# Splitting the score and output steps of a state-space mixer kernel by TensorE array division, loading its replicated rows in four transfers, and reordering five engine queues

## The chip, the core and the metric

The kernel runs on one core of one Trainium2 chip. The metric is the device time of one execution in microseconds; the median of three runs of the kernel before is 1105.48 us. The engines are named as in the profile: PE (TensorE, matmuls), DVE (VectorE), ACT (ScalarE), POOL (GpSimd) and SP (SyncE, which here only issues transfers). Each works through its own queue in order, and they wait for each other through semaphores.

## The reference, cut to what matters

Input x has 8 sequences of 1024 tokens with 256 features. The output is `x + mixer(xn) + experts(xn)`, with `xn` the layer norm of x.

```python
def reference(x, ...):
    xn = layernorm(x)
    return x + mixer(xn) + experts(xn)

def mixer(x):                                  # 8 heads of 64, state of 32 complex numbers
    zxbcdt = x @ in_proj_w.T                   # z, xBC, dt
    xBC = silu(causal_conv4(xBC) + conv_b)     # x_ssm (512), B (64), C (64)
    theta = clip(theta_base + tanh(x @ w1) @ w2, -pi/2, pi/2)
    log_z = complex(-(lambda_base + eta * theta**2) * dt, theta * dt)
    # per head: state_t = exp(log_z_t) * state_(t-1) + B_t * x_t * dt;  y_t = real(C_t . state_t)
    y = scan(log_z, B, C, x_ssm * dt) + x_ssm * D
    g = y * silu(z)
    return (g * rsqrt(mean(g * g) + eps) * norm_w) @ out_proj_w.T

def experts(x):                                # 8 experts, each token goes to the best one
    probs = softmax(x @ router_w + router_b)
    return max(probs) * (x @ expert_w[argmax(probs)] + expert_b[argmax(probs)])
```

## The kernel before

All data are float32. A first part (the function `prepare`, up to about 224 us) does the layer norm, routing and expert products and leaves their results in device memory; the change does not touch it. The rest is `whole_mixer`. It goes over 32 *macros* of 256 tokens (MT), four to a sequence, each of two *tiles* of 128 tokens (`ch` 0 and 1). (A second version, `halved_mixer`, is only entered for data with strong decay; this input does not enter it.)

For a macro m the *front* steps make what the scan needs, and the *back* steps do the scan in matrix form:

- Front: PE projects (`front_x` for two macros at once, thus only for even m, in five column tiles `ct`; `front_z_a`, `front_z_b`; all line L876), makes theta (`front_theta`, L902) and turns x by transposes (`front_turn`, L932). ACT empties the accumulators (`front_x`, L1074 and L1075), makes silu, sine and exponential. DVE does the convolution (`front_conv`, L1304, fifteen steps of 128x512 for two macros, so every second macro has them), clip (L1311), angle, phase and decay scans (L1319, L1333, L1341), `front_waves` (L1353, L1356, L1360), the products with C and B (`front_cin` L1366 and L1367, `front_cin_sum`, `front_cown`, `front_cown_sum` L1386 and L1387), and `front_bup` (L1392, L1393).
- Replication: B and C of a macro are on 128 partitions in `xbc`. SP stores them to device memory (`bounce`, L775) and reads them back so that every partition has all four parts (`replicate`, L783, into the single buffer `rep`). ACT (`front_bpart`, L1158) and DVE (`front_cin`, `front_cown`) read `rep`. Four `stack_*` functions (L789, four transfers each) rearrange `grow`, `cin`, `bup` and `cown` for PE.
- Back, for each tile: `back_turn` (L944) transposes bup; `back_scores` makes the scores, first 8 products of `grow_s` with `cown_s` (L956), then 8 of `bup_s` with `cin_s` (L960); DVE's `back_mask` (L1400) reads them from the accumulator `bank_s`; `back_update` (L973) and `back_state` (L1411) carry the state; `back_y` adds 8 products with `att` (L985) and 8 with `state_in` (L989); `back_gate` (L1421) multiplies by the gate; `back_out` (L998) and `back_square_sum` (L1006) make the output and its norm; ACT's `back_ms` (L1188), POOL's `back_rms` (L1504, a power of 128x1) and ACT's `back_final` (L1195) finish it. POOL gathers the expert rows (`back_gather`, L1484), adds x (`back_add_x`, L1490) and the mixer's output (`back_add_o`, L1497) in transfers that accumulate, and SP stores the tile (`store`, L827).

The number of rows and columns of the array that a product uses is its array *division*; the profile writes it behind the names. Whole-array products are 128*128 (L876, L932, L944, L998, L1006); L956 is 64*128, L960 and L989 are 64*64, L973 and L985 are 128*64, and L902 is 49*128. The two products of a pair `e` sit on different halves of the array.

The order of the work is written out by hand. Each engine has a prologue and then a loop `for m in range(MACROS)` that calls the steps with different offsets (`front_x(m + 3, 0)` beside `back_y(m, 0)`), so that fronts run two to four macros ahead of backs. A step whose m lies outside 0 to 31 does nothing. Waits are inside the steps: for example `replicate(m)` waits until macro m - 1 has no more use for `rep`:

```python
def replicate(m):
    after(sp, s["bpart"], 2 * m)
    after(sp, s["cown"], 2 * m)
    sp.wait_ge(bc_out, 16 * (m + 1))
```

`back_gather(m, ch)` waits for the store of macro m - 2 (buffers go by m % 2) and for `back_scale` of the tile two before; `back_rms` waits for `back_ms`; `front_x` on ACT stands in ACT's queue among `back_final`, `back_scale` and others.

## Time and profile before

| what | value |
|---|---|
| median of 3 runs | 1105.48 us (1105.22 to 1111.55) |
| the profiled execution itself | 1113.84 us, span from first to last instruction 1112.0 us |
| busy, share of the span | PE 88%, DVE 83%, ACT 77%, POOL 34% |
| chain that ended last | PE 36%, DVE 14%, ACT 13%, DMA 6% of the span |

The profiled execution is 8.4 us over the median of the runs, so sums made from its rows are first compared with 1113.84 us. A row of the timeline gives the start and the length in microseconds, the engine, the line, the operation, output and inputs, the division or shape, and how many instructions were merged; what stands in brackets is the idle time before it and what ended it. Every float32 product has two records, so a step of 8 products shows as x16. Lengths of neighbours overlap a little because instructions are pipelined; the distance from one start to the next is what a step takes from its engine.

### The profile page before, as it was taken

How to read it: one execution, taken by the hardware profiler on the slowest of the kernel's cores; microseconds unless marked ns; L12 is line 12 of the kernel's file. 1: busy time of each engine (PE TensorE's matmuls, PEld its weight loads, DVE VectorE, ACT ScalarE, POOL GpSimd, SP SyncE). 2: the span in 40 equal slices, each digit the busy share in tenths (PEclk: the TensorE clock that was granted, in tenths of full speed). 3: DMA queues.
4: the chain of work that ended last, by engine and by line, in shares of the span. 5: the costliest groups of instructions: out<-in, count | busy, mean ns of one | idle time of the engine just before them, and what ended most of it. 6: DMA issues, size and time to landing. Idle time of an engine off the chain costs nothing.

```text
span 1112.0 us, 25153 instructions
## 1 busy us (share of the span) xinstructions
PE 978.6 (88%) x8702; PEld 804.4 (72%) x8702; DVE 927.2 (83%) x1485; ACT 854.2 (77%) x1772; POOL 383.0 (34%) x349
## 2 busy tenths in 40 slices
PE   4962789776999999999999999999999999999984
PEld 2532577554788888888887878787888888887874
DVE  5849632258989899999999999999999999999861
ACT  3954222148779898999899989889899998899972
POOL 1200777200043424333334243443423433334242
PEclk9985799976899999999999999999999999999997
DMA  7969466524447475656574756556576657474662
GB/s 243 323 229 391 141 206 198 152 68 138 121 132 197 130 203 142 201 137 196 148 200 135 204 149 170 168 150 185 156 192 164 189 137 205 140 203 122 176 181 55
DMA packets 136675, 193.99 MB, mean 174 GB/s; under 512 B 19582, under 2 KB 92719, under 8 KB 135136
## 3 DMA queue, kind: packets, MB, share of 16 engines
q1 hardware_dynamic: 101056, 146.69, 39.8%
q0 software_dynamic: 24960, 34.62, 17.1%
q10 hardware_dynamic: 10528, 11.01, 2.9%
q8 instruction: 72, 1.18, 0.4%
q14 instruction: 59, 0.48, 0.1%
HBM read 75.99 MB, written 40.63 MB: 105 GB/s over the span
## 4 chain that ended last, share of the span: by engine, by line
PE 36%; DVE 14%; ACT 13%; DMA 6%; issue 6%; SPq 4%; POOL 0%; ACTq 0%; POOLq 0%; DVEq 0%
PE ps L876 12%; DVE conv L1304 9%; DMA rep<-bc_d 5%; PE ps L956 4%; PE ps L989 3%; PE ps L985 3%; PE ps L998 3%; SPq L789 3%; PE ps L960 2%; PE ps L973 2%; PE ps L1006 2%; PE ps L902 2%; PE ps L932 2%; ACT bpart L1158 2%; PE ps L944 1%
## 5 line engine op out<-in xcount | busy, mean ns | idle before, releaser
L876 PE MATMUL ps<-xn_in,win 128*128 128x256 f32 x1152 | 276.7, 394 | 22.1 <-ACT conv L1075 13.6
L876 PEld LDWEIGHTS ps<-xn_in,win 128*128 128x128 f32 x1152 | 218.9, 195 | 64.1 <-ACT conv L1075 16.7
L1504 POOL TENSOR_TENSOR rms<-ms,cst 128x1 f32<-128x1 f32 x64 | 94.1, 1470 | 325.0 <-ACT ms L1188 325.0
L1304 DVE SCALAR_TENSOR_TENSOR conv<-x_pre,col,conv 128x512 f32<-128x512 f32 x240 | 161.9, 745 | 10.1 <-ACT conv L1075 10.1
L1484 POOL DMA_INDIRECT plus_tile<-expert_d,slot_of x64 | 88.8, 1387 | 217.7 <-DMA out<-plus_tile 213.2
L998 PE MATMUL ps<-wout,g 128*128 128x256 f32 x512 | 121.3, 380 | 0.8 <-DVE g L1421 0.8
L998 PEld LDWEIGHTS ps<-wout,g 128*128 128x128 f32 x512 | 93.4, 190 | 11.7 <-DVE g L1421 1.0
L1400 DVE TENSOR_TENSOR att<-ps,cst 128x1024 f32<-128x1024 f32 x64 | 77.7, 1214 | 24.1 <-PE ps L960 24.0
L531 POOL DMA_INDIRECT r_tiles<-xn_d,token_of x72 | 68.9, 957 | 71.5 <-POOLq L397 48.5
L1110 ACT ACTIVATE ps<-xbc,col 128x128 f32<-128x128 f32 x256 | 78.9, 358 | 2.6 <-DVE g L1421 2.6
L661 DVE TENSOR_TENSOR r_tiles<-ps,r_expw 128x256 f32<-128x256 f32 x72 | 25.5, 416 | 65.6 <-PE ps L549 65.6
L1074 ACT ACTIVATE x_pre<-ps 128x512 f32<-128x512 f32 x80 | 47.8, 598 | 38.8 <-PE ps L876 38.8
L583 ACT ACTIVATE r_tiles<-ps 128x1024 f32<-128x1024 f32 x18 | 18.4, 1024 | 76.2 <-PE ps L540 76.2
L985 PE MATMUL ps<-att,x_tok 128*64 128x128 f32 x1024 | 71.3, 283 | 4.5 <-DVE att L1400 4.5
L956 PE MATMUL ps<-cown_s,grow_s 64*128 64x128 f32 x1024 | 74.4, 285 | 0.4 <-DMA cown_s<-cown 0.4
L956 PEld LDWEIGHTS ps<-cown_s,grow_s 64*128 64x128 f32 x1024 | 62.1, 187 | 16.5 <-issue 16.5
L549 PE MATMUL ps<-r_expw,r_tiles 128*128 x288 | 69.1, 389 | 3.9 <-issue 3.9
L989 PE MATMUL ps<-cin_s,state_in 64*64 64x128 f32 x1024 | 70.9, 278 | 0.0
L1497 POOL DMA_DIRECT2D plus_tile<-o_tile x64 | 56.8, 888 | 36.1 <-ACT o_tile L1195 35.3
L1006 PEld LDWEIGHTS ps<-cst,gsq 128*128 128x128 f32 x512 | 64.7, 191 | 3.8
L549 PEld LDWEIGHTS ps<-r_expw,r_tiles 128*128 128x128 f32 x288 | 51.8, 191 | 18.1 <-issue 12.7
L985 PEld LDWEIGHTS ps<-att,x_tok 128*64 128x64 f32 x1024 | 57.3, 141 | 10.3 <-issue 10.3
(172 smaller groups left out, 2250.1 us busy)
## 6 DMA issues: line engine op xcount, KB each, us to landing
cin_s<-cin SPq DMA_DIRECT2D x128, 129.0 KB, 3.2
rep<-bc_d SPq DMA_DIRECT2D x64, 256.0 KB, 5.0
grow_s<-grow SPq DMA_DIRECT2D x128, 128.0 KB, 2.6
cown_s<-cown SPq DMA_DIRECT2D x128, 128.0 KB, 2.1
bup_s<-bup SPq DMA_DIRECT2D x128, 128.0 KB, 2.2
expert_d<-r_tiles ACTq DMA_DIRECT2D x18, 512.0 KB, 3.4
xn_d<-r_tokens SPq DMA_DIRECT2D x16, 512.0 KB, 4.5
xnT_d<-r_turned SPq DMA_DIRECT2D x4, 2048.0 KB, 24.2
```

Source lines behind the costliest of these rows:

```text
L549: last = nc.tensor.matmul(e_Y[b][:, t // 2, (t % 2) * D_MODEL:(t % 2 + 1) * D_MODEL], e_xT[b][:, kt, t * P:(t + 1) * P], w8[:, bass.ds(e + ...
L876: last = nc.tensor.matmul(dst, win[:, kt, n * P:(n + 1) * P], xn_in[b][:, kt, :], start=(kt == 0), stop=(kt == KT - 1))
L956: nc.tensor.matmul(bank_s[:, e, q * P:(q + 1) * P], grow_s[b][both(e), place(q), here], cown_s[b][both(e), place(q), here], start=True, st ...
L985: nc.tensor.matmul(bank_y[both(e), q * P:(q + 1) * P], x_tok[b][:, ch, own], att[ch][:, e * PAIRS + q, :], start=False, stop=False, skip_g ...
L989: last = nc.tensor.matmul(bank_y[both(e), q * P:(q + 1) * P], state_in[ch][both(e), place(q), :], cin_s[b][both(e), place(q), here], start ...
L998: nc.tensor.matmul(bank_o[:, 0:D_MODEL], g[ch][:, q, :], wout[:, q, :], start=(q == 0), stop=(q == PAIRS - 1))
L1006: last = nc.tensor.matmul(bank_o[:, D_MODEL:D_MODEL + 1], gsq[:, q, :], k("ones")[:, 0:1], start=(q == 0), stop=(q == PAIRS - 1))
L1110: last = nc.scalar.activation(bank_y[:, q * P:(q + 1) * P], xbc[m % XBC_BUFS][:, q, ch * P:(ch + 1) * P], ACT.Copy, scale=c("D", q))
L1304: nc.vector.scalar_tensor_tensor(conv[:, ct, :], x_pre[:, ct, tap:tap + PT], c("conv_w", ct * D_CONV + tap), conv[:, ct, :], ALU.mult, ALU ...
L1400: nc.vector.tensor_tensor(att[ch][:, :, :], bank_s[:, :, :].rearrange("p e (h t) -> p (e h) t", h=4), k("causal")[:, None, :].broadcast_to ...
L1484: pool.indirect_dma_start(plus_tile[m % 2][ch][:, :], None, expert_d, bass.IndirectOffsetOnAxis(ap=slot_of[:, t:t + 1], axis=0)).then_inc( ...
L1504: nc.gpsimd.tensor_tensor(rms[ch][:, :], ms[ch][:, :], k("minushalf")[:, 0:1], ALU.pow).then_inc(s["rmsd"], 1)
```

## The change

1. `back_scores` becomes two steps: `back_own` (the 64*128 products, waits for `grow_s` and `cown_s`) and `back_cross` (the 64*64 products, waits for `cin_s` and `bup_s`). Each of them adds to `scored`, so the counts that others wait for double. `back_y` becomes `back_y_att` and `back_y_state`.
2. The scratch `bc_d` is 128 rows of 256 numbers in the layout of `xbc`; `replicate` issues four transfers of 32 partitions (rows of 1 KB) instead of two of 64 partitions (rows of 4 KB).
3. The prologue and loop of every queue are written in another order. `load_dt` and `front_lamdt` get one more wait each.

The steps of a macro are the same before and after on PE, DVE, ACT and POOL; SP issues two transfers more for each macro. (`halved_mixer` reads the new layout of `bc_d` too.)

```diff
-        bc_d = scratch("bc_d", (NBLK, 4, MT))
+        bc_d = scratch("bc_d", (P, MT))
...
                 def load_dt(m):
                     after(sp, s["lamdt"], m - 1)
+                    after(sp, s["angle"], m - 1)
...
                     for e in range(2):
-                        sp.dma_start(rep[e * HEADDIM:(e + 1) * HEADDIM, :, :].rearrange("p n t -> p (n t)"),
-                                     bc_d.rearrange("k n t -> k (n t)")[:, None, :].broadcast_to([NBLK, 2, 4 * MT])).then_inc(s["repd"], 16)
+                        for half in range(2):
+                            sp.dma_start(rep[e * HEADDIM + half:(e + 1) * HEADDIM:2, :, :], bc_d.rearrange("(n k) t -> k n t", n=4)).then_inc(s["repd"], 16)
...
              def sync_mixer(sp):
...
                 for m in range(MACROS):
-                    load_dt(m + 4)
-                    load_hidden(m + 4)
-                    bounce(m + 3)
-                    stack_cin(m + 2)
+                    stack_cown(m + 2)
                     stack_bup(m + 2)
+                    replicate(m + 3)
                     store(m, 0)
-                    stack_cown(m + 2)
-                    replicate(m + 3)
                     store(m, 1)
+                    load_hidden(m + 5)
                     load_xn(m + 6)
+                    load_dt(m + 5)
                     stack_grow(m + 3)
+                    bounce(m + 4)
+                    stack_cin(m + 3)
...
-                def back_scores(m, ch):
+                def back_own(m, ch):
...
-                    for landed in (grow_landed, cin_landed, bup_landed, cown_landed):
+                    for landed in (grow_landed, cown_landed):
...
+                def back_cross(m, ch):
+                    b, t = m % 2, m * TPM + ch
                     first, second = slice(ch * P, ch * P + CH), slice(ch * P + CH, (ch + 1) * P)
+                    for landed in (cin_landed, bup_landed):
+                        pe.wait_ge(landed[b], STACK * (m // 2 + 1))
...
                 def back_mask(m, ch):
-                    dve.wait_ge(s["scored"], 2 * t + 2)
+                    dve.wait_ge(s["scored"], 4 * t + 4)
...
             def vector_mixer(dve):
...
                 for m in range(MACROS):
-                    front_cown_sum(m + 1)
+                    front_cown_sum(m + 2)
+                    front_conv(m + 4, 0, 6)
...
             def gpsimd_mixer(pool):
...
                 for m in range(MACROS):
-                    back_gather(m + 3, 0)
-                    back_add_x(m + 2, 0)
+                    back_add_o(m + 3, 1)
+                    back_rms(m + 4, 0)
```

On PE, this is the second half of a macro without convolution (a short macro) and the scores of the next one, before. In the names, `ps` is an accumulator, `x_tok` and `b_tok` are turned x and bup, `xn_in` and `win` the projection.

```order
L902 MATMUL ps<-hidden,wl2s 128x256 x2
L973 MATMUL ps<-x_tok,b_tok 64x64 x8
L985 MATMUL ps<-att,x_tok 64x128 x8
L989 MATMUL ps<-cin_s,state_in 64x128 x8
L876 MATMUL ps<-xn_in,win 128x256 x8
L944 MATMUL ps<-cst,bup_s 128x128 x4
L998 MATMUL ps<-wout,g 128x256 x4
L956 MATMUL ps<-cown_s,grow_s 128x128 x8
L960 MATMUL ps<-cin_s,bup_s 64x64 x8
L973 MATMUL ps<-x_tok,b_tok 64x64 x8
```

The same stretch of PE's queue in the changed kernel, from the scores of tile 1 on:

```order
L960 MATMUL ps<-cown_s,grow_s 128x128 x8
L906 MATMUL ps<-hidden,wl2s 128x256 x2
L972 MATMUL ps<-cin_s,bup_s 64x64 x8
L1016 MATMUL ps<-wout,g 128x256 x4
L1024 MATMUL ps<-cst,gsq 128x1 x4
L880 MATMUL ps<-xn_in,win 128x256 x4
L985 MATMUL ps<-x_tok,b_tok 64x64 x8
L996 MATMUL ps<-att,x_tok 64x128 x8
L1007 MATMUL ps<-cin_s,state_in 64x128 x8
L880 MATMUL ps<-xn_in,win 128x256 x4
L936 MATMUL ps<-cst,xbc 128x128 x4
L1016 MATMUL ps<-wout,g 128x256 x4
```

Theta (L902, now L906) moved between the two score steps, and of the two gate projections (L876 x8, now L880 x4 twice) one moved ahead of the update (L973, now L985), so that one instead of both stands between the output products of tile 1 (L998, now L1016) and the state products before them (L989, now L1007).

On POOL, this is one macro before, from the norm of tile 0 to the next macro's. `plus_tile` is the tile that is stored, `x_loaded` and `o_stored` count the added x and the stores that have landed.

```order
L1504 TENSOR_TENSOR rms<-ms,cst 128x1 [waits final,meansq]
L1484 DMA plus_tile<-expert_d,slot_of 128x256 [waits xplus,o_stored0]
L1490 DMA plus_tile<-x 128x256 [waits xplus] x2
L1484 DMA plus_tile<-expert_d,slot_of 128x256 [waits xplus,o_stored1]
L1504 TENSOR_TENSOR rms<-ms,cst 128x1 [waits final,meansq]
L1497 DMA plus_tile<-o_tile 128x256 [waits x_loaded0,final]
L1497 DMA plus_tile<-o_tile 128x256 [waits x_loaded1,final]
```

And the same on POOL in the changed kernel:

```order
L1574 TENSOR_TENSOR rms<-ms,cst 128x1 [waits final,meansq]
L1554 DMA plus_tile<-expert_d,slot_of 128x256 [waits xplus,o_stored0]
L1560 DMA plus_tile<-x 128x256 [waits xplus]
L1554 DMA plus_tile<-expert_d,slot_of 128x256 [waits xplus,o_stored1]
L1567 DMA plus_tile<-o_tile 128x256 [waits x_loaded0,final]
L1574 TENSOR_TENSOR rms<-ms,cst 128x1 [waits final,meansq]
L1560 DMA plus_tile<-x 128x256 [waits xplus]
L1567 DMA plus_tile<-o_tile 128x256 [waits x_loaded1,final]
```

The adding of the output of tile 0 moved ahead of the norm of tile 1, and one of the two added x behind it.

## Rows read from the trace of the kernel before

**Rows 1.** The page, its first line.
```profile
span 1112.0 us, 25153 instructions
```

**Rows 2.** Busy time by stage: stretch, its length, then busy us (instructions) of each engine, clock.
```profile
223.00:288.00 65.00, 46.53 (x186) 34.86 (x188) 48.21 (x70) 44.91 (x79) 2.00 (x3) 0.71 0.30 93
288.00:1072.00 784.00, 753.84 (x7483) 640.87 (x7480) 750.52 (x1026) 712.03 (x1509) 284.27 (x240) 0.99 0.61 168
1072.00:1112.00 40.00, 22.44 (x278) 19.29 (x277) 9.47 (x13) 11.49 (x31) 11.45 (x14) 0.85 0.39 94
```

**Rows 3.** Waits of DVE from 288 to 1072: total us, times, longest.
```profile
DVE att L1400 <- PE ps L960: 17.2, 15, 2.2
DVE frac L1346 <- ACT frac L1125: 9.3, 14, 0.7
DVE epos L1353 <- ACT epos L1143: 4.2, 10, 0.6
DVE g L1421 <- PE ps L989: 4.1, 17, 0.6
```

**Rows 4.** Timeline of PE, around the end of a short macro.
```profile
610.07 1.89 PE L998 MATMUL ps<-wout,g 128*128 128x256 f32 x8
611.80 0.95 PE L1006 MATMUL ps<-cst,gsq 128*128 128x1 f32 x8
...
617.18 3.72 PE L876 MATMUL ps<-xn_in,win 128*128 128x256 f32 x16
...
621.18 1.89 PE L998 MATMUL ps<-wout,g 128*128 128x256 f32 x8
623.00 1.16 PE L956 MATMUL ps<-cown_s,grow_s 64*128 64x128 f32 x16
624.09 0.68 PE L960 MATMUL ps<-cin_s,bup_s 64*64 64x64 f32 x16
```

**Rows 5.** Timeline of DVE: start and end of that macro, and one row later.
```profile
603.57 1.20 DVE L1400 TENSOR_TENSOR att<-ps,cst 128x1024 f32<-128x1024 f32 x1
...
618.21 0.66 DVE L1421 TENSOR_TENSOR g<-ps,z_gate 128x512 f32<-128x512 f32 x1
...
619.88 0.69 DVE L1353 TENSOR_TENSOR epos<-epos,dt_in 128x512 f32<-128x512 f32 x1 [0.40 <-ACT epos L1143]
620.57 1.23 DVE L1356 TENSOR_TENSOR wave<-trig,eneg 128x1024 f32<-128x1024 f32 x1
621.71 1.22 DVE L1360 TENSOR_TENSOR grow<-trig,epos 128x1024 f32<-128x1024 f32 x1
622.85 1.39 DVE L1333 TENSOR_TENSOR_SCAN angle<-cst,frac,angle 128x256 f32<-128x256 f32 x2
625.13 1.22 DVE L1400 TENSOR_TENSOR att<-ps,cst 128x1024 f32<-128x1024 f32 x1 [0.89 <-PE ps L960]
...
645.16 0.42 DVE L1411 TENSOR_TENSOR state_in<-ps,cin_s 128x256 f32<-128x256 f32 x1
```

**Rows 6.** Timeline of SP, the same macro.
```profile
615.66 2.39 SPq L789 DMA_DIRECT2D cown_s<-cown  x4
618.16 1.20 SPq L783 DMA_DIRECT2D rep<-bc_d  x2
```

**Rows 7.** Transfers from 288 to 1072: count, KB each, median us from issue to landing.
```profile
rep<-bc_d SPq DMA_DIRECT2D x60, 256.0 KB, 5.0
...
out<-plus_tile SPq DMA_DIRECT2D x58, 128.0 KB, 3.4
...
dt_in<-dtT_d SPq DMA_DIRECT2D x112, 64.0 KB, 2.8
```

**Rows 8.** Timeline of POOL.
```profile
624.60 1.07 POOL L1484 DMA_INDIRECT plus_tile<-expert_d,slot_of  x1 [4.15 <-DMA out<-plus_tile]
...
641.05 4.62 POOL L1504 TENSOR_TENSOR rms<-ms,cst 128x1 f32<-128x1 f32 x1 [9.26 <-ACT ms L1188]
```

**Rows 9.** Waits of ACT from 288 to 1072, the longest.
```profile
ACT o_tile L1195 <- POOL rms L1504: 30.3, 12, 2.7
```

More of the change, by code:

```diff
@@ L793, in stack_grow @@
                     b = m % 2
-                    after(sp, s["scored"], 4 * (m - 1))
+                    after(sp, s["scored"], 8 * (m - 1))
                     sp.wait_ge(s["grown"], m + 1)
@@ L800, in stack_cin @@
                     b = m % 2
-                    after(sp, s["scored"], 4 * (m - 1))
+                    after(sp, s["scored"], 8 * (m - 1))
                     after(sp, s["yout"], TPM * (m - 1))
@@ L810, in stack_bup @@
                     b = m % 2
-                    after(sp, s["scored"], 4 * (m - 1))
+                    after(sp, s["scored"], 8 * (m - 1))
                     after(sp, s["bturned"], TPM * (m - 1))
@@ L818, in stack_cown @@
                     b = m % 2
-                    after(sp, s["scored"], 4 * (m - 1))
+                    after(sp, s["scored"], 8 * (m - 1))
                     sp.wait_ge(s["cown"], 2 * (m + 1))
@@ L955, in back_scores @@
                         for e in range(2):
-                            nc.tensor.matmul(bank_s[:, e, q * P:(q + 1) * P], grow_s[b][both(e), place(q), here], cown_s[b][both(e), place(q), here], start=True, stop=True)
+                            last = nc.tensor.matmul(bank_s[:, e, q * P:(q + 1) * P], grow_s[b][both(e), place(q), here], cown_s[b][both(e), place(q), here], start=True, stop=True)
+                            if q == PAIRS - 1:
+                                last.then_inc(s["scored"], 1)
+                @macro
+                def back_cross(m, ch):
+                    b, t = m % 2, m * TPM + ch
                     first, second = slice(ch * P, ch * P + CH), slice(ch * P + CH, (ch + 1) * P)
+                    for landed in (cin_landed, bup_landed):
+                        pe.wait_ge(landed[b], STACK * (m // 2 + 1))
                     for q in range(PAIRS):
@@ new lines, in tensor_mixer @@
+                front_theta(3)
+                back_own(0, 1)
+                back_y_att(0, 0)
+                back_y_state(0, 0)
+                back_cross(0, 1)
+                front_turn(1, 1)
+                front_z_a(2)
+                back_out(0, 0)
+                back_square_sum(0, 0)
+                back_update(0, 1)
+                back_y_att(0, 1)
+                back_y_state(0, 1)
+                back_own(1, 0)
+                back_cross(1, 0)
+                back_turn(1, 0)
@@ new lines, in tensor_mixer @@
+                front_z_b(2)
+                back_out(0, 1)
+                back_square_sum(0, 1)
+                back_turn(1, 1)
+                for m in range(MACROS):
+                    back_update(m + 1, 0)
+                    back_y_att(m + 1, 0)
+                    back_y_state(m + 1, 0)
+                    front_x(m + 4, 0)
+                    front_x(m + 4, 1)
+                    front_x(m + 4, 2)
+                    front_x(m + 4, 3)
+                    front_turn(m + 2, 0)
+                    back_own(m + 1, 1)
+                    front_theta(m + 4)
+                    back_cross(m + 1, 1)
+                    front_x(m + 4, 4)
+                    back_out(m + 1, 0)
+                    back_square_sum(m + 1, 0)
+                    front_z_a(m + 3)
+                    back_update(m + 1, 1)
+                    back_y_att(m + 1, 1)
+                    back_y_state(m + 1, 1)
+                    front_z_b(m + 3)
+                    front_turn(m + 2, 1)
+                    back_out(m + 1, 1)
+                    back_own(m + 2, 0)
+                    back_cross(m + 2, 0)
+                    back_turn(m + 2, 0)
+                    back_square_sum(m + 1, 1)
+                    back_turn(m + 2, 1)
@@ new lines, in vector_mixer @@
+                front_cin(1)
+                front_cin_sum(1)
+                back_mask(0, 0)
+                front_cown(1)
+                front_lamdt(2)
+                front_cown_sum(1)
+                back_state(0, 0)
+                back_gate(0, 0)
+                front_bup(1)
+                front_decay(2)
+                back_mask(0, 1)
+                front_frac(2)
+                front_clip(3)
+                front_angle(3)
+                back_state(0, 1)
+                back_gate(0, 1)
```

282 lines of the change are left out of this document (148 added, 134 removed).

## The prediction

> **What bounds the kernel now.** I read the busy time by stage first. The span is 1112.0 us [rows 1]. The mixer has three stages: a lead-in to 288 us, thirty macros from 288 to 1072 us, and a tail [rows 2]. The middle is 784 us long; DVE is busy for 750.52 us of it and PE for 753.84 us, at a granted clock of 0.99, ACT for 712.03 us [rows 2]. So DVE and PE share the bound: a pair of macros (a short one and one with the fifteen convolution steps, which I call long) takes 784 / 15 = 52.3 us, of which DVE works 50.0. DVE's work is not changed, so in the middle the change can win at most the 33.5 us in which DVE stands idle, 2.23 us per pair.
>
> Then the waits of DVE, to see where those 33.5 us are. They sum to 34.8 us: 17.2 of scores that come late from PE, 9.3 and 4.2 of late results of ACT, 4.1 of late output products [rows 3]. No transfer is among them. Half of the prize lies in one edge: DVE's mask waits for the scores.
>
> Then the timelines of the end of a short macro, PE beside DVE, to see why scores are late. DVE's gate of tile 1 starts at 618.21 and the next mask at 625.13, after 0.89 us of waiting [rows 5]. In the same stretch PE runs both gate projections (617.18, 3.72 us), a transpose, the output products (621.18) and then the scores, which end at about 624.7 [rows 4]. DVE had the epos wait of 0.40 too [rows 5]. So PE, not DVE, sets the start of the next macro there, while DVE has 6.92 - 0.40 - 0.89 = 5.63 us of work between gate and mask.
>
> **The change part by part.**
>
> Divisions. Output products take 1.73 us to the next step when that has the same division (610.07 to 611.80) and 1.82 when it is the 64*128 scores (621.18 to 623.00) [rows 4]: a change of division costs 0.09 us of PE. Counted in the queue, with the 49 rows of theta taken as the 64-row division, a pair has 27 changes before and 24 after: theta now stands beside the 64*128 scores, while the split of scores and state products adds none. That is 3 x 0.09 = 0.28 us of PE per pair, 4 us in fifteen pairs. It is worth nothing where PE waits for DVE, so it is no term of its own; it lowers PE's work to about 50 us per pair, the same as DVE's.
>
> The order of PE. One gate projection (half of 3.72, 1.8 us) leaves the stretch between the state products and the scores. From the gate of tile 1 PE then needs the output products (1.82), the 64*128 scores (1.09) and the 64*64 scores (0.6): 3.5 us, about 4.1 counted from the gate's start, as the gate takes 0.58 itself. DVE has gate, phase, state and waves in that time: 0.6 + 1.3 + 0.4 + 0.69 + 1.14 + 1.14 = 5.3 us [rows 4, 5]. So the scores should be there some 1.1 us before the mask, where they are now 0.89 late. I take the 17.2 us of that wait down to 4.
>
> The order of DVE and ACT. The two waits for ACT (frac 9.3, epos 4.2) go where ACT is early enough. Epos now has gate, phase and state between it and the decay scan that exp needs, some 2.3 us more cover than its 0.4 us wait [rows 5]; rounding stands a whole stretch ahead of frac. I take the 13.5 us down to 6. ACT also lost 30.3 us to POOL's norm, up to 2.7 at once [rows 9]. The norm at 641.05 took 4.62 us, while DVE ran convolution steps and sums on two inputs from SBUF, and it ended at 645.67, half a microsecond after DVE's state step, which reads the accumulator, had begun at 645.16 [rows 5, 8]. In the new order clip, which reads the accumulator too, comes 1.8 us after the mask of tile 1 in a long macro, so the norm of tile 0 should be held for less. That cover keeps ACT's gain; what it costs when it is missed is the second rival.
>
> Adding up: DVE's idle time in the middle goes from 33.5 to about 4 + 6 + 3.5 = 13.5 us, or 0.9 us per pair. Gain 20 us.
>
> Replicate. Before it is issued 618.16 - 603.57 = 14.6 us into a short macro, behind the 2.4 us of issuing cown [rows 5, 6]. Now bup is stacked between. The DVE steps in front of the end of bup are the ten that stood in front of the end of cown, so bup is ready where cown was, cown goes out earlier, and replicate is issued at 14.6 us again. It takes four issues of 0.6 us instead of two [rows 6], and the last leaves 1.85 us after the first. Bounds for landing: 2.8 us, as for 64 KB in rows of 1 KB that are read from device memory for all partitions, or 5.0 us as now [rows 7]. That is 4.7 to 6.9 us from the first issue, against 5.6 now. I take 5.1, near the rows of 1 KB, as size and source are the same. The reader is DVE's first product with C at about 1.1 us into the next macro, 20.2 + 1.1 = 21.3 us: 14.6 + 5.1 = 19.7 is hidden by 1.6 us, 14.6 + 6.9 = 21.5 is late by 0.2, 3 us in fifteen pairs; each further microsecond costs 15. An earlier landing wins nothing, as no product waits for it now [rows 3]. The Trainium skill says in DMA: Bandwidth & Descriptors, under Rules for kernel authors, that two transfers to disjoint partition halves run one after the other on the same engines, so that one should be used. By that rule the four bring nothing and the upper bound holds, 3 us instead of nothing; the trace cannot decide it, as no pair of such transfers stands beside a single one.
>
> SP's two further issues per macro are 1.2 us; they push back the stores, and behind those hidden, xn and dt, which the next macros need some 10 us later. Lead-in and tail: the first gate projection is now emptied later by ACT, and DVE does the products of macro 1 before the first mask. The lead-in has 65 - 48.21 = 16.8 us of idle DVE and the tail 30.5 [rows 2]. I see no step that removes them and take 0, with 5 us either way.
>
> **Sum.** 1113.84 - 20 = 1093.8 us for an execution like the profiled one. That one is 8.4 us over the median of the runs; the same gain from 1105.48 gives 1085.5, forecast 1086.
>
> **The rivals.**
>
> First, the waits only move. PE and DVE both have 50 us of work in a pair; PE stands in two chains, and turn steps wait for ACT's copies. If DVE keeps 1.5 to 2.2 us of idle time per pair, the gain is 0 to 0.7 x 15 = 11 us: 1095 to 1105. For it: both engines are 96% busy now [rows 2], so a slip of a few tenths on either is passed on. Against it: the largest wait has a stated cause, which the order takes away. This is also the case where the changed divisions do what they say but PE was not what DVE waited for.
>
> Second, slower: the norm of tile 1 on POOL. In the new queue it stands behind gather, added x, gather and added output, and the first gather waits for a store that SP now issues after replicate, 17 us into a short macro. With 3.4 us to landing [rows 7] and four POOL steps of about 1.05 us [rows 8] the norm starts 24.7 us after the mask, 4.5 us into the long macro. DVE's gate of tile 0 reads the accumulator at about 4.9 to 5.5, and lets it through. The gather at 624.60 had to wait 4.15 us for its store [rows 8]. If stores land 1 us later than the median, the norm comes after the gate, and DVE then runs products, sums and ten convolution steps on SBUF alone. ACT's final and, behind it, the second column tile for that same convolution wait. DVE then stands still at its second convolution step until norm, final and copy are done, 2.3 to 2.7 us (the longest wait of ACT now [rows 9]). Idle time per pair becomes 0.9 + 2.5 = 3.4 us against 2.23: +1.17 x 15 = 17 us, 1122 us. The case decides from a norm that begins later than 5.5 us into a long macro. The Trainium skill, GPSIMD Engine Reference, Specifications, says that GpSimd shares its SBUF interfaces with VectorE and contends with instructions that have two SBUF inputs; the 4.62 us norm agrees.
>
> **How the numbers follow.** Forecast (DVE keeps about 0.9 us of idle time per pair): chance 0.57, 1086 us, its own range 1070 to 1094. Waits only move: 0.28, 1095 to 1105. Norm held behind the convolution: 0.15, 1117 to 1128. The lower end is the forecast with nearly all idle time gone, 33.5 us, less the lead-in's doubt: 1070. The upper end takes in the lower edge of the second rival: 1118. A measurement of this kernel tells about 1% (11 us) from no change. Faster by more than that (under 1094.4): 0.57; within: 0.28; slower (over 1116.5): 0.15.
>
> **What would show it right or wrong.** Right: in the profile after, the wait of the mask (now L1452) for the scores (L972) falls from 17.2 to under 6 us, DVE's idle time in the middle is near 13 us, a pair takes about 51 us, and output products followed by scores still show 1.82 us. Replicate lands under 4 us after each issue and no product with C waits for it. Wrong in size: those waits appear under other names (gate L1473, conv, state L1463) with the same sum. Wrong in sign: norms (L1574) of over 4 us that begin just after a gate, ACT's final (L1239) waiting for them, and DVE idle inside its convolution.

## The result, and the profile after

The changed kernel takes 1081.87 us (median of 10 executions, 1081.27 to 1087.33) beside 1107.32 us for the kernel before on the same chip: a ratio of 0.9764, 95% interval 0.9738 to 0.979. The profiled execution took 1082.72 us, 31.1 less than the one of before.

First the page's first line and the busy time by stage; the stages are cut at the same places of the work, and the columns are those of [rows 2].

```profile
span 1080.9 us, 25314 instructions
```

```profile
223.00:288.00 65.00, 43.76 (x176) 33.47 (x176) 50.55 (x72) 43.77 (x76) 4.19 (x5) 0.77 0.31 97
288.00:1043.00 755.00, 744.12 (x7490) 632.86 (x7489) 744.94 (x1024) 718.49 (x1513) 277.13 (x239) 1.00 0.61 175
1043.00:1080.90 37.90, 22.28 (x278) 19.20 (x276) 8.84 (x13) 11.48 (x30) 11.37 (x14) 0.86 0.40 92
```

Against [rows 2] the middle is 755 us long instead of 784, and DVE stands idle for 755 - 744.94 = 10.1 us of it instead of 33.5. DVE's idle time in the lead-in goes from 16.8 to 14.5 us, in the tail from 30.5 to 29.1. The time comes out of the middle: 29.0 of the 31.1 us, and 2.1 out of the tail. Of the 29.0 us, 23.4 are idle time of DVE and 5.6 are its busy time, which the prediction took as unchanged. The lead-in holds 2.3 us more of it than before; for the rest the instruction counts (1026 and 1024) show no step that is gone.

Where DVE's idle time was, and where it is now: the waits of DVE from 288 to 1043 (total us, times, longest), beside [rows 3].

```profile
DVE att L1452 <- PE ps L972: 6.2, 15, 1.3
DVE g L1473 <- PE ps L1007: 2.1, 4, 1.3
DVE epos L1405 <- ACT epos L1187: 0.5, 1, 0.5
DVE state_in L1463 <- PE ps L985: 0.4, 1, 0.4
```

The mask's wait for the scores fell by 11.0 us, frac's is gone (9.3), epos fell by 3.7, the gate by 2.0: 26.0 us. ACT's wait for POOL's norm fell from 30.3 [rows 9] to 2.8, in the same view of ACT:

```profile
ACT o_tile L1239 <- POOL rms L1574: 2.8, 12, 0.3
```

The timeline of DVE around one pair of macros, with the masks that begin it, its second macro and the next pair, and the two gates:

```profile
590.40 1.22 DVE L1452 TENSOR_TENSOR att<-ps,cst 128x1024 f32<-128x1024 f32 x1
...
605.32 0.68 DVE L1473 TENSOR_TENSOR g<-ps,z_gate 128x512 f32<-128x512 f32 x1
...
610.80 1.22 DVE L1452 TENSOR_TENSOR att<-ps,cst 128x1024 f32<-128x1024 f32 x1 [0.31 <-PE ps L972]
...
615.89 0.69 DVE L1473 TENSOR_TENSOR g<-ps,z_gate 128x512 f32<-128x512 f32 x1
...
640.78 1.23 DVE L1452 TENSOR_TENSOR att<-ps,cst 128x1024 f32<-128x1024 f32 x1
```

A pair is read as the time between two such masks: 640.78 - 590.40 = 50.38 us here. Below, "a pair" is the mean over the second to fourteenth of a profile, without the first, which still fills, and the last, which drains. It is 50.45 us here and 52.27 in the kernel before. Since executions and chips differ by up to 1% in all and most pairs of one profile lie within 0.2 us of each other, the pair is the finer measure in what follows.

PE around the end of the short macro, beside [rows 4]:

```profile
604.76 1.99 PE L880 MATMUL ps<-xn_in,win 128*128 128x256 f32 x8
...
607.03 1.89 PE L1016 MATMUL ps<-wout,g 128*128 128x256 f32 x8
608.85 1.16 PE L960 MATMUL ps<-cown_s,grow_s 64*128 64x128 f32 x16
609.94 0.68 PE L972 MATMUL ps<-cin_s,bup_s 64*64 64x64 f32 x16
```

One gate projection stands there now (604.76), the scores end at about 610.5 and the mask has waited 0.31 us. Output products still take 1.82 us to scores of another division (607.03 to 608.85); to a step of the same division they take 1.72 us (from 627.80).

Norms on POOL, the first of tile 0 and the others of tile 1, and the copies of the middle (count, KB, median us to landing), beside [rows 7, 8]:

```profile
601.27 2.19 POOL L1574 TENSOR_TENSOR rms<-ms,cst 128x1 f32<-128x1 f32 x1 [2.29 <-ACT ms L1232]
...
615.78 0.99 POOL L1574 TENSOR_TENSOR rms<-ms,cst 128x1 f32<-128x1 f32 x1
...
897.99 1.00 POOL L1574 TENSOR_TENSOR rms<-ms,cst 128x1 f32<-128x1 f32 x1
```

```profile
rep<-bc_d SPq DMA_DIRECT2D x120, 128.0 KB, 2.8
```

The longest norm of the changed kernel takes 2.22 us. But the one at 615.78, in a long macro, starts 0.11 us before DVE's gate at 615.89, and the one at 897.99, in a short macro, 0.04 us after its gate:

```profile
897.95 0.68 DVE L1473 TENSOR_TENSOR g<-ps,z_gate 128x512 f32<-128x512 f32 x1
```

Late norms of that kind became the main thread of the experiments.

### The profile page after: what moved, and what is told of

It is laid out like the page before. It is cut to its first block, busy times and chain, and to the rows that moved or that the text cites. A ratio compares the mean times of both kernels' runs of the same rounds, so it can differ in the third digit from the quotient of the medians.

```text
span 1080.9 us, 25314 instructions
## 1 busy us (share of the span) xinstructions
PE 965.6 (89%) x8702; PEld 795.0 (74%) x8702; DVE 923.3 (85%) x1485; ACT 859.4 (80%) x1773; POOL 378.2 (35%) x349
## 4 chain that ended last, share of the span: by engine, by line
issue 20%; PE 18%; DVE 17%; ACT 9%; POOL 8%; SPq 4%; DMA 2%; DVEq 0%; POOLq 0%; ACTq 0%
PE ps L880 7%; DVE conv L1355 5%; SPq L789 2%; POOL rms L1574 2%; PE ps L1016 2%; POOL plus_tile L1567 2%; POOL plus_tile L1554 2%; POOL plus_tile L1560 2%; PE ps L960 2%; PE ps L1007 2%; PE ps L996 1%; SPq L784 1%; DVE prod L1431 1%; ACT xbc L1145 1%; DVE prod L1432 1%
## 5 line engine op out<-in xcount | busy, mean ns | idle before, releaser
L880 PE MATMUL ps<-xn_in,win 128*128 128x256 f32 x1152 | 278.5, 393 | 13.9 <-DVE theta L1362 6.8
L880 PEld LDWEIGHTS ps<-xn_in,win 128*128 128x128 f32 x1152 | 214.6, 193 | 51.5 <-issue 13.6
L1554 POOL DMA_INDIRECT plus_tile<-expert_d,slot_of x64 | 107.5, 1679 | 217.9 <-DMA out<-plus_tile 207.0
L1574 POOL TENSOR_TENSOR rms<-ms,cst 128x1 f32<-128x1 f32 x64 | 77.2, 1206 | 218.5 <-ACT ms L1232 218.4
L1016 PE MATMUL ps<-wout,g 128*128 128x256 f32 x512 | 123.0, 383 | 1.7 <-DVE g L1473 1.0
L1016 PEld LDWEIGHTS ps<-wout,g 128*128 128x128 f32 x512 | 93.4, 190 | 14.4 <-DVE g L1473 1.5
L1560 POOL DMA_DIRECT2D plus_tile<-x x64 | 60.8, 954 | 108.8 <-ACT plus_tile L1225 108.8
L1118 ACT ACTIVATE x_pre<-ps 128x512 f32<-128x512 f32 x80 | 47.7, 597 | 30.5 <-PE ps L880 28.5
L1567 POOL DMA_DIRECT2D plus_tile<-o_tile x64 | 68.8, 1075 | 6.9 <-DMA plus_tile<-x 6.1
L1007 PE MATMUL ps<-cin_s,state_in 64*64 64x128 f32 x1024 | 69.8, 275 | 0.0
L996 PE MATMUL ps<-att,x_tok 128*64 128x128 f32 x1024 | 67.0, 273 | 0.5 <-DVE att L1452 0.5
```

Of the source, the lines that this page charges most:

```text
L880: last = nc.tensor.matmul(dst, win[:, kt, n * P:(n + 1) * P], xn_in[b][:, kt, :], start=(kt == 0), stop=(kt == KT - 1))
L1007: last = nc.tensor.matmul(bank_y[both(e), q * P:(q + 1) * P], state_in[ch][both(e), place(q), :], cin_s[b][both(e), place(q), here], start ...
L1016: nc.tensor.matmul(bank_o[:, 0:D_MODEL], g[ch][:, q, :], wout[:, q, :], start=(q == 0), stop=(q == PAIRS - 1))
L1554: pool.indirect_dma_start(plus_tile[m % 2][ch][:, :], None, expert_d, bass.IndirectOffsetOnAxis(ap=slot_of[:, t:t + 1], axis=0)).then_inc( ...
L1560: pool.dma_start(plus_tile[m % 2][ch][:, :], x[t * P:(t + 1) * P, :], accum_op=ALU.add).then_inc(x_loaded[ch], 16)
L1567: pool.dma_start(plus_tile[m % 2][ch][:, :], o_tile[ch][:, :], accum_op=ALU.add).then_inc(o_added[ch], 16)
```

## The experiments

Ratios are to the kernel before, run on the same chip; its own median was 1107 to 1116 us from one chip to the next. A norm that takes over 4 us, where an undisturbed one takes 0.56, is called held.

| run | edit | ratio, 95% interval | pair, us | norms over 4 us |
|---|---|---|---|---|
| before | | 1 | 52.27 | 11 |
| changed | | 0.9764, 0.9738 to 0.979 | 50.45 | 0 |
| e1 | form of replicate alone | 0.9999, 0.9981 to 1.0016 | 52.65 | 14 |
| e2 | changed, old replicate | 0.9739, 0.9716 to 0.9762 | 50.44 | 1 |
| e3 | changed, 4 divisions more | 0.9762, 0.9729 to 0.9795 | 50.82 | 0 |
| e4 | changed, gate projections together | 0.9888, 0.9848 to 0.9929 | 52.08, median 50.72 | 4 |
| e5 | e4, norm earlier | 0.9767, 0.9736 to 0.9798 | 50.68 | 0 |
| e6, e9 | changed, norm after the gate | 1.0511 and 1.051 (1.0468 to 1.0552) | about 58 with a held norm | 11 in e9 |
| e7 | before, gate projection first | 1.0883, 1.0847 to 1.092 | 58.55 | 12 |
| e8 | changed, copy earlier | 0.9772, 0.9738 to 0.9805 | 50.40 | 0 |
| e10 | changed, DVE's queue of before | 1.1276, 1.1215 to 1.1337 | 60.48 | 5 |
| e11 | only DVE's and SP's queues changed | 1.0431, 1.0399 to 1.0463 | 54.56 | 0 |
| e12 | changed, e2 + e8 + earlier norm | 0.9726, 0.9703 to 0.9749 | 50.40 | 0 |

**e1 and e2, the form of the transfer.** e1 has the loops of the kernel before on all engines and the changed kernel's replicate; e2 the opposite:

```diff
-                        for half in range(2):
-                            sp.dma_start(rep[e * HEADDIM + half:(e + 1) * HEADDIM:2, :, :], bc_d.rearrange("(n k) t -> k n t", n=4)).then_inc(s["repd"], 16)
+                        sp.dma_start(rep[e * HEADDIM:(e + 1) * HEADDIM, :, :].rearrange("p n t -> p (n t)"),
+                                     bc_d.rearrange("k n t -> k (n t)")[:, None, :].broadcast_to([NBLK, 2, 4 * MT])).then_inc(s["repd"], 16)
```

> The replicate's new form with the queues of before: replicate in four transfers of 1 KB rows, the scores counted in four steps of a tile, and every engine's queue in the order of before. Theory (the order of the queues wins the 25.5 us, the form of the transfer wins nothing): within 4 us of the kernel before, 1103 to 1111 us, with the copy landing in about 2.8 us instead of 5.0 and the mask's wait for scores still 15 to 20 us in the middle stage. Rival (the earlier landing is what wins, 2.2 us in each of 30 macros, as the copy stands in the chain of before with 5 per cent): 1097 us or less.

> The changed kernel with the replicate of before: two transfers of 4 KB rows. Theory: the landing comes 2.2 us later less the 1.2 us of two issues saved, and is hidden; the same time within 3 us, 1079 to 1085 us. Rival (the form wins): 1095 us or more, with DVE's first product with C waiting for the copy.

The transfers of e1 from 288 to 1072 us:

```profile
rep<-bc_d SPq DMA_DIRECT2D x120, 128.0 KB, 4.4
```

and of e2 from 288 to 1043:

```profile
rep<-bc_d SPq DMA_DIRECT2D x60, 256.0 KB, 3.8
```

The form alone changes nothing clear of noise, and taking it back costs nothing that can be seen: the pair stays at 50.44 us. (e1's pair of 52.65 us is longer than the 52.27 before, with 14 long norms instead of 11. e2 had one long norm, of 5.14 us, in its last pair, which the mean leaves out: 47.63 us instead of 40.76.) e1's landing was expected at 2.8 us and came at 4.4. The landing fell from 5.0 [rows 7] to 3.8 us with the new order alone, to 4.4 with the new form alone and to 2.8 with both. In the changed kernel SP issues the four at 605.35, 606.03, 606.70 and 607.34, so the last lands 2.0 + 2.8 = 4.8 us after the first issue; with two it is 0.6 + 3.8 = 4.4. e1's waits of DVE include 1.5 us for the copy, in 2 of 30 macros, and e2's none.

**e3, the divisions.** In the changed kernel, with four changes more in a pair:

```diff
-                    front_turn(m + 2, 0)
                     back_own(m + 1, 1)
-                    front_theta(m + 4)
+                    front_turn(m + 2, 0)
                     back_cross(m + 1, 1)
                     front_x(m + 4, 4)
+                    front_theta(m + 4)
                     back_out(m + 1, 0)
```

> The changed kernel with a transpose between the 64*128 and the 64*64 scores of tile 1 and theta behind the last input projection: four changes of the array's division more in a pair, the same work. Theory: a change costs 0.09 us, so 0.37 us a pair and 5.6 us in all if PE sets the pace throughout, less where it doesn't: 1083 to 1088 us. Rival (the fewer divisions are what wins, 25.5 us for three): 1107 us or more.

The pair went from 50.45 to 50.82 us: 0.37, as four times 0.09. Over 15 pairs that is 5.6 us; the ratio, 0.9762, does not show it, as its interval of 0.6% is about as wide. Steps also changed places, and what that alone does is in the same 0.37. So the changes of division come out at the price that the trace gave, and here in full, but they are not what won 25 us.

**e4, the gate projection.** The first gate projection back beside the second one:

```diff
-                    front_z_a(m + 3)
                     back_update(m + 1, 1)
                     back_y_att(m + 1, 1)
                     back_y_state(m + 1, 1)
+                    front_z_a(m + 3)
                     front_z_b(m + 3)
```

> The changed kernel with both gate projections back between the state products of tile 1 and the scores, as before. Theory (this one projection is what made the scores late): the scores come up to 1.8 us later in each macro, the mask's wait goes from 6 us to 30 us or more, and the time to 1095 to 1115 us. Rival (PE is full in any order, and only the sum of its work counts): the earlier gate takes back what the scores lose, within 4 us of the changed kernel, 1078 to 1086 us.

Neither holds; the median, 1104.82 us, lies in the theory's range, but not by its reason. Most pairs take 50.6 to 50.7 us, 0.2 more than in the changed kernel, where the theory wanted 0.9 or more. But four pairs take 55.2, 57.3, 57.8 and, at the end, 46.1 us where the changed kernel takes 40.8. Four norms of 5.1 us stand in those four pairs. One of them, in e4's timelines of POOL, DVE, ACT and PE:

```profile
801.24 5.12 POOL L1574 TENSOR_TENSOR rms<-ms,cst 128x1 f32<-128x1 f32 x1
```

```profile
801.16 0.71 DVE L1473 TENSOR_TENSOR g<-ps,z_gate 128x512 f32<-128x512 f32 x1
...
805.83 1.25 DVE L1452 TENSOR_TENSOR att<-ps,cst 128x1024 f32<-128x1024 f32 x1
...
816.11 0.69 DVE L1473 TENSOR_TENSOR g<-ps,z_gate 128x512 f32<-128x512 f32 x1 [3.60 <-PE ps L1007]
...
823.75 1.23 DVE L1452 TENSOR_TENSOR att<-ps,cst 128x1024 f32<-128x1024 f32 x1 [2.40 <-PE ps L972]
```

```profile
806.39 0.47 ACT L1239 ACTIVATE o_tile<-ps,rms 128x256 f32<-128x256 f32 x1 [4.68 <-POOL rms L1574]
```

```profile
807.01 3.75 PE L1016 MATMUL ps<-wout,g 128*128 128x256 f32 x8 [3.69 <-ACT o_tile L1239]
810.55 1.71 PE L1024 MATMUL ps<-cst,gsq 128*128 128x1 f32 x8
```

and e4's busy time in three stretches (PE first, the granted clock in the third column from the end):

```profile
796.00:806.00 10.00, 7.29 (x102) 6.02 (x100) 10.00 (x14) 5.71 (x15) 9.70 (x5) 0.94 0.69 196
806.00:815.00 9.00, 7.99 (x50) 6.96 (x50) 5.34 (x8) 7.64 (x19) 2.66 (x4) 0.50 0.66 192
815.00:824.00 9.00, 9.00 (x83) 7.69 (x81) 5.49 (x8) 8.00 (x14) 4.99 (x4) 1.00 0.58 146
```

The norm begins 0.08 us after DVE's gate, and lasts until half a microsecond after the next mask has begun; between the two DVE works on SBUF alone. ACT's final waits for it 4.68 us, PE's output products wait for final, because they reuse the bank that it reads, and PE stands idle for 3.69 us. Then PE runs at a granted clock of 0.50, the 1.2 GHz level: output products take 3.54 us to the next step instead of 1.7 to 1.8. DVE loses 3.60 + 2.40 us at PE's late products. Seven more norms of e4 start 0.03 to 0.07 us after their gate, and pass in about 1.0 us, as that of the changed kernel at 897.99: started at the same point, a norm may be held or not. Nor do the four held ones cost the same. Behind the first (543.34) PE idles 3.63 us and is back at a clock of 1.00 from 553 on, and the pair is 4.6 us longer; behind the one above the clock is still 0.75 from 812 to 818, and the pair is 6.7 us longer.

**e5, the same with an earlier norm.** e4 with one more line moved, on POOL:

```diff
                     back_add_x(m + 4, 1)
+                    back_rms(m + 4, 1)
                     back_gather(m + 5, 1)
                     back_add_o(m + 4, 0)
-                    back_rms(m + 4, 1)
```

> Gate projections beside one another as in the run before (there a pair took 50.67 us as a rule, against 50.45 in the changed kernel, and three pairs 4.6 to 7.3 us more), and POOL's norm of tile 1 moved ahead of the second gather, two DMA steps earlier. Theory (each of the three long pairs is a norm of 5.1 us, begun just as DVE's gate ended and held until the mask; ACT's final, PE's output products and PE's clock follow it): no norm over 2.5 us, all pairs 50.5 to 50.9 us, the clock 1.00 throughout the middle, ratio to the kernel before 0.976 to 0.982. Rival (the late scores themselves stall DVE, and the norm only follows): three or so long pairs remain, ratio 0.986 to 0.992.

No norm is held, all pairs take 50.6 to 50.75 us, the ratio is 0.9767. So the long pairs of e4 came from the norm, and the gate projection's place by itself is worth 0.2 us of a pair.

**e6 and e9, the norm made late.** The changed kernel with a wait added:

```diff
                     back_add_o(m + 4, 0)
+                    if 0 <= m + 4 < MACROS - 1:
+                        pool.wait_ge(s["gated"], TPM * (m + 5) + 1)
                     back_rms(m + 4, 1)
```

> The changed kernel with a wait added: POOL's norm of tile 1 starts only when DVE's gate of tile 0 of the next macro is done, the same work. Theory of the second rival of the prediction, with its price as the gate run showed it: the norm is held until the next mask, 4 to 5 us in a short macro and about 10 us in a long one, PE's output products wait for ACT's final, PE's clock falls to 0.50 for a stretch, and each held norm costs 4 to 7 us: 8 to 14 us a pair, ratio to the kernel before 1.08 to 1.17. The prediction's own price (2.5 us a pair, at DVE's convolution): ratio 1.00 to 1.02. Rival (a held norm is hidden behind other work): ratio 0.975 to 0.980.

> The kernel of the late norm once more, for a trace of its usual time (1164 to 1172 us, 5.1 per cent over the kernel before, while the one profiled took 2.3 times that). Theory, with the price of that ratio: 1.0511 less 0.977 is 82 us, 5.5 us a pair; in the trace the norm of a long macro lasts about 10 us, from DVE's gate to its mask, PE's output products and x projections wait for ACT behind it, and PE's clock is 0.50 for some of each pair. Rival (the added wait itself, through POOL's DMA steps and the stores, makes the macro longer): norms under 5 us, and the long waits at stores and gathers.

Both gave 5.1% over the kernel before, 7.5 points over the changed one: less than e6's theory (8 to 17%) and more than the prediction's own price (0 to 2%). The execution of e6 that left a trace took 2677 us where the others took 1164 to 1172, for a reason that was not found, so the trace is read in e9. Its norms on POOL, in a short and in a long macro, and the first PE step that waits:

```profile
664.23 4.42 POOL L1574 TENSOR_TENSOR rms<-ms,cst 128x1 f32<-128x1 f32 x1 [3.74 <-DVE g L1473]
...
692.48 1.47 POOL L1574 TENSOR_TENSOR rms<-ms,cst 128x1 f32<-128x1 f32 x1 [9.23 <-DVE g L1473]
```

```profile
669.30 3.75 PE L1016 MATMUL ps<-wout,g 128*128 128x256 f32 x8 [3.65 <-ACT o_tile L1239]
```

Its busy time after that (clock 0.51):

```profile
668.00:678.00 10.00, 8.70 (x24) 6.89 (x24) 5.61 (x9) 8.35 (x19) 2.96 (x4) 0.51 0.66 198
```

The chain is e4's, in each pair whose norm is held. The first two such pairs take 55.3 us, 4.9 more than in the changed kernel, and from the seventh on a pair takes 58.0 to 58.2 us, 7.6 more, for one held norm each. After the first held norm the clock is 0.72 from 500 to 506 us and 1.00 behind that; after that of the seventh pair it is 0.51 from 610 to 616 and 0.64 to 622. One earlier pair, whose late norms were not held, took 53.2 us, so some of the cost can be the added wait's own. In size the theory held per norm, or nearly; in place it did not: the norm of the long macro, expected at 10 us, ran through DVE's second product in 1.47 us and cost little. Why it got through there is open.

**e7, the gate projection in the kernel before.**

```diff
                     front_x(m + 3, 4)
+                    front_z_a(m + 2)
                     back_update(m, 1)
                     back_y(m, 1)
-                    front_z_a(m + 2)
                     front_z_b(m + 2)
```

> The kernel before with one edit: the first gate projection stands ahead of the state's update of tile 1, so that 1.8 us of PE leave the stretch between the state products and the scores. The prediction's step: the mask's wait falls from 17 us to 4 to 6 us, a pair from 52.4 to 51.5 us, ratio to the kernel before 0.985 to 0.990. What the gate run suggests instead (the same move is worth 0.2 us of a pair): a pair of 52.1 to 52.4 us, ratio 0.995 to 1.000, and the wait turns up at the gate.

Both expectations failed by far: 8.8% slower. The trace of e7, by POOL, ACT, PE and DVE, in the long macro:

```profile
617.02 4.61 POOL L1504 TENSOR_TENSOR rms<-ms,cst 128x1 f32<-128x1 f32 x1 [8.99 <-ACT ms L1188]
```

```profile
621.66 0.47 ACT L1195 ACTIVATE o_tile<-ps,rms 128x256 f32<-128x256 f32 x1 [2.69 <-POOL rms L1504]
```

```profile
623.83 2.63 PE L876 MATMUL ps<-xn_in,win 128*128 128x256 f32 x8 [3.72 <-ACT conv L1075]
```

```profile
627.57 0.42 DVE L1411 TENSOR_TENSOR state_in<-ps,zero_dec 128x256 f32<-128x256 f32 x1 [6.36 <-PE ps L973]
```

The kernel before has this held norm too [rows 8]. There PE waits 1.2 us for ACT's copies behind it (the rows are shown further down), here 3.7. The moved projection needs the bank that those copies empty, and the update behind it is what DVE's state step needs: a move that is worth 0.2 us in the changed kernel brings the norm onto the path in the kernel before.

**e8, the one wait that PE has left.** On ACT of the changed kernel:

```diff
                     back_reseed(m + 2, 0)
+                    front_round(m + 4)
+                    back_b(m + 2, 0)
                     back_seed(m + 2, 0)
-                    back_b(m + 2, 0)
-                    front_round(m + 4)
                     front_z(m + 3, 1)
```

> The changed kernel with ACT's copy of the first turned B tile, and the rounding, ahead of ACT's seed of the output accumulator. Theory (PE sets the pace of the changed kernel, and its one wait in a pair, 0.70 us for this copy in a long macro, counts in full): the wait is gone, a pair takes 49.8 to 50.0 us instead of 50.45, ratio to the kernel before 0.968 to 0.973. Rival (DVE sets the pace too, or the products wait for the later seed): a pair of 50.3 us or more, ratio 0.976 or more.

The theory failed: the pair is 50.40 us. In thirteen pairs PE's wait for that copy went from 8.4 to 4.3 us, so it was halved and did not go away, and DVE was busy for 650.54 us of those 655.50 (third number of e8's busy time):

```profile
338.50:994.00 655.50, 651.16 (x6455) 550.61 (x6453) 650.54 (x898) 623.51 (x1314) 232.88 (x207) 1.00 0.60 175
```

That is 50.0 us of a pair's 50.4, so DVE's own work leaves less than 0.4 us to win.

**e10 and e11, queues exchanged whole.** e10 has DVE's prologue and loop of the kernel before in the changed kernel, e11 those of PE, ACT and POOL (the split steps each standing where the one step stood):

```diff
                 for m in range(MACROS):
-                    back_mask(m + 1, 0)
-                    front_cin(m + 2)
...
+                    back_mask(m, 0)
+                    back_state(m, 0)
+                    front_cin(m + 1)
...
```

> The changed kernel with DVE's queue of before, all other queues as changed. Theory (the waits of DVE for ACT, 13 us in the kernel before, went by DVE's own order, as phase stands between decay and the waves and rounding a stretch ahead of frac): waits for frac or epos are back, 0.5 us or more a pair, and the ratio to the kernel before is 0.985 or more, over 1 if the other queues wait for DVE's steps in the changed order. Rival (PE's and ACT's order alone made the 1.9 us of a pair): ratio 0.974 to 0.980.

> The queues of DVE and SP as changed, those of PE, ACT and POOL as before. Theory (the gain is made by queues that fit one another, no queue has a share of its own): no faster than the kernel before, ratio 0.995 to 1.10, with DVE waiting for ACT or PE in new places. Rival (DVE's order has its share alone, 0.9 us of a pair, the waits for frac and epos): ratio 0.985 to 0.990.

Both are slower than the kernel before. In e10 frac does not wait, against the theory; DVE waits for PE (338 to 990 us, about eleven pairs), and ACT waits 56.4 us for DVE's scan of lambda:

```profile
DVE att L1452 <- PE ps L972: 52.2, 17, 5.0
DVE state_in L1463 <- PE ps L985: 42.2, 13, 6.3
```

In e11, same stretch, about twelve pairs, it is DVE that waits for ACT's rounding:

```profile
DVE frac L1370 <- ACT frac L1148: 38.9, 12, 3.3
```

DVE's queue has no share of the gain that can be had without the others; the queues of PE, ACT and POOL were not exchanged one by one. A gain by queue can't be read from such exchanges.

**e12, three edits together.** The diffs of e2, e8 and the POOL line of e5.

> The changed kernel with three edits at once: the replicate in two transfers of 4 KB rows, POOL's norm of tile 1 ahead of the second gather, and ACT's copy and rounding ahead of the seed. Theory (DVE works 50.1 us of each 50.4 us pair, so little is left): pairs of 50.3 to 50.5 us, no norm over 2.5 us, ratio 0.972 to 0.977, not to be told from the changed kernel's 0.9764. Rival (the three free something together): a pair under 50.2 us, ratio under 0.970.

The pairs take 50.40 us and the ratio is 0.9726. Its interval overlaps the changed kernel's, so it is not shown to be better.

## Why the prediction came out as it did

The time was 1081.9 us against 1086 forecast, inside the forecast's own range. That it came so close is in part luck, as the largest term went mostly by another cause than the one stated. By its own steps:

**The bound and the prize** held. DVE's 33.5 us were the most to be won; 10.1 are left where 13.5 were forecast, and DVE's work of 50.0 to 50.1 us is now the floor of a pair of 50.4.

**The order of PE: the time was about right, the cause was not.** The step said that one gate projection less takes the mask's wait from 17.2 to 4 us; it fell to 6.2, a gain of 11.0. But put back without a held norm (e5) that projection costs 0.2 us a pair, about 3 of the 11 us. The estimate that scores come 1.1 us ahead of the mask failed as well: it began PE's time with the output products, while the other gate projection and a transpose (604.76 to 607.03, 2.27 us) still stand in front of them and end 1.7 us after the gate's start. The scores are 0.31 us late.

What made scores late in the steady pairs of the kernel before was mostly the held norm. Its own trace shows it, once pairs are told apart. The norm of tile 0 in the long macro took 4.61 or 4.62 us in eleven pairs, and 0.82 in three. In all fourteen it began 6.81 us after DVE's mask of tile 1, in the same convolution steps, so they differ in the norm and not in what came before it. Two such rows of POOL in the kernel before:

```profile
485.14 0.82 POOL L1504 TENSOR_TENSOR rms<-ms,cst 128x1 f32<-128x1 f32 x1 [9.26 <-ACT ms L1188]
```

```profile
536.30 4.61 POOL L1504 TENSOR_TENSOR rms<-ms,cst 128x1 f32<-128x1 f32 x1 [8.94 <-ACT ms L1188]
```

Behind each of the eleven, ACT's final waits 2.7 us for the norm, ACT's copies behind final are late, and PE's gate projections wait for the bank that those copies empty. Behind the three short ones they don't wait. PE behind the norm of 485.14 and behind that of 536.30:

```profile
490.68 3.72 PE L876 MATMUL ps<-xn_in,win 128*128 128x256 f32 x16
```

```profile
543.12 3.72 PE L876 MATMUL ps<-xn_in,win 128*128 128x256 f32 x16 [1.21 <-ACT conv L1075]
```

and PE's waits from 288 to 1072, a view that the prediction did not draw on:

```profile
PE ps L876 <- ACT conv L1075: 13.3, 11, 1.2
...
PE ps L902 <- DMA hidden<-hiddenT_d: 0.8, 1, 0.8
```

The pairs that follow the three short norms (from 500.03, 865.35 and 916.51) take 51.05, 51.16 and 51.70 us. Of the other ten, nine take 52.25 to 52.50 and one, whose mask waits 2.2 us, 54.11. DVE's waits in the kernel before, in the pair from 865.35 to 916.51:

```profile
DVE frac L1346 <- ACT frac L1125: 0.7, 1, 0.7
DVE g L1421 <- PE ps L989: 0.2, 1, 0.2
```

and in the pair from 708.33 to 760.73:

```profile
DVE att L1400 <- PE ps L960: 0.7, 1, 0.7
...
DVE epos L1353 <- ACT epos L1143: 0.4, 1, 0.4
```

With both gate projections in the old place, the mask and epos do not wait in the first two pairs behind a short norm. In the third the mask waits 0.7 us, after PE's theta waited 0.75 us for the transfer of `hidden`, the only such wait in the middle. So of 52.4 - 50.45 = 1.9 us, some 1.2 or 1.3 go with the held norm, and 0.7 is frac's wait. e1, in the old order, had the norm held in all fourteen long macros and 14 such waits of PE (17.2 us); its steady pairs take 52.2 to 52.8 us but for two of 53.9 and 54.1. This is read from traces and not from an edit: the kernel before with only its norm freed was not run.

**The order of DVE and ACT** was under-sized: 13.5 us were taken down to 6, and 0.5 is left. Which move took frac's 9.3 us away is not shown; with DVE's old queue (e10) they did not come back. The step named the norm, but only as ACT's gain, with a cover that clip ends. The cover came out as said: the norm of 601.27 lasts until 603.46, half a microsecond after this clip began, and ACT's wait for norms fell by 27.5 us.

```profile
602.95 0.68 DVE L1362 TENSOR_SCALAR theta<-ps 128x512 f32<-128x512 f32 x1
```

What the step left out is where those waits of ACT went: by way of PE's gate projections into the mask's and epos' waits, which it priced under other causes.

**The divisions** came out at 0.09 us each, and were wrongly left out of the sum. In the changed kernel PE's busy time and waits fill the middle, so e3's four count in full, 0.37 us; by that price, an estimate, the three removed are worth 0.28 us a pair, 4 us of time that the new order would otherwise need.

**Replicate** did what was said: issued 605.35 - 590.40 = 14.95 us into a short macro (14.6 forecast), landed 4.8 us after the first issue (5.1), and no product waits. The rule of the Trainium skill, DMA: Bandwidth & Descriptors, Rules for kernel authors, that transfers to disjoint partition halves serialize and bring nothing over one, points the same way as e2: 4.8 us in four, 4.4 in two. No run here issues one.

**The first rival** (waits only move) did not occur: the four waits shown that remain sum to 9.2 us. **The second** (the norm of tile 1) did not occur in the changed kernel's profile, and came close. The forecast that POOL starts it 4.5 us into a long macro came out as 615.78 - 610.80 = 4.98, and the gate is at 5.09. But its place was wrong: in a long macro a norm that started behind the gate was not held (e9), and the held ones of e4 and e9 stand in short macros, with no convolution behind them. And its price was the term most in error: 2.5 us a pair, by a wait at DVE's convolution, against 4.6 to 7.6 for one held norm in e4 and e9, by way of ACT's final, PE's output products and the clock. With the norm late in each macro the time would be 1.051 x 1107 = 1164 us on the chip of the result, far above the range's upper end of 1118.

## What to carry to other kernels

When pairs of the same loop take two lengths in one trace, set the two beside each other before pricing a wait: the instruction that differs (here a POOL step of one column, 0.8 or 4.6 us) may be the cause of waits that all name other engines. A small step on POOL whose result two engines need should stand early in its queue, well clear of long runs of DVE on SBUF; moving it ahead by two DMA steps took back the 1.2% that e4 had lost. Do not price the queue of one engine alone where five orders were made to fit: the same move was worth 0.2 us of a pair in one set of orders and cost 6 in the other.

## What the runs showed of the hardware

- A POOL operation on one column, 0.56 us when nothing disturbs it, was held for 4.2 to 5.1 us while DVE ran products, sums and convolution steps on SBUF, in e4, e7, e9, e10 and in the kernel before. It ended about 0.5 us after DVE began a step that reads the accumulator (e4: 805.83, end 806.36) or went idle (e7: end 621.63). The Trainium skill, GPSIMD Engine Reference, Specifications, names the shared SBUF interfaces and DVE instructions with two SBUF inputs as the place of contention. The held norms agree. But whether one is held is not settled by what DVE runs: three norms of the kernel before began at the same point of the same steps as the eleven held ones and took 0.82 us, seven of e4 that began at the point of its four held ones took about 1.0, and those of e9's long macros 1.5. What decides it is not shown.
- After 3.69 us without work PE's granted clock was 0.50 in the next 9 us of e4, though PE was busy for 7.99 of them, and 1.00 after. By an estimate from these rows, 7.99 us at half the clock hold some 4 us of work at the full one, so the slow products cost about as much again as the idle time.
- The same copy landed in 5.0, 4.4, 3.8 or 2.8 us, by its form and by what else was under way. A landing time read in one order does not carry over to another.
